# Order of the accumulating matmuls in the edge loop of a graph network: the edge-weight product moved from a stage of its own to the head of the gather stage, the source product to its tail

**Profiler page.** How to read it: one execution, slowest core, us unless ns; L and a number is a source line. 1 busy time by engine, 2 the same in 40 slices (tenths; PEclk the granted TensorE clock), 3 DMA queues, 4 the chain that set the end, 5 groups by cost and what they waited for, 6 DMA issues and landing times. The chain is left out here.

```text
span 10229.4 us, 321610 instructions
## 1 busy us (share of the span) xinstructions
PE 9496.5 (93%) x114216; PEld 8678.5 (85%) x115000; DVE 7689.9 (75%) x25057; ACT 4805.7 (47%) x9321; POOL 2444.9 (24%) x3828
## 2 busy tenths in 40 slices
PE   2999999999999998999899999968999999999997
PEld 1887888888888887999899999958999999999995
DVE  7999999999999998444455544436888888888884
ACT  1877877778777787000000000014555555555553
POOL 3555445554455443000000000001111111111110
PEclk9999999999999999999799999957999999999998
DMA  2322332223233233766477676634333333333332
GB/s 59 90 85 84 88 87 86 85 85 87 84 87 87 85 87 94 198 190 190 111 192 192 182 195 192 192 71 134 92 91 93 96 93 92 91 94 95 94 91 73
DMA packets 849623, 1149.21 MB, mean 112 GB/s; under 512 B 204300, under 2 KB 585462, under 8 KB 848004
## 3 DMA queue, kind: packets, MB, share of 16 engines
q1 hardware_dynamic: 818806, 1112.73, 39.1%
q0 software_dynamic: 28224, 26.62, 1.0%
q10 hardware_dynamic: 1840, 0.53, 0.0%
HBM read 777.40 MB, written 361.77 MB: 111 GB/s over the span
## 5 line engine op out<-in xcount | busy, mean ns | idle before, releaser
L811 ACT ACTIVATE RB<-PS 128x1024 fp8e4<-128x1024 f32 x2401 | 2438.7, 1024 | 558.0 <-PE PS L689 516.3
L570 POOL TENSOR_SCALAR OH<-iot,kd 128x102 bf16<-128x102 bf16 x3440 | 2008.0, 602 | 1817.7 <-DVE ddc L866 1781.9
L1912 POOL DMA_INDIRECT Qx<-tab_q,tidx x294 | 423.2, 1440 | 5476.9 <-DVE skt L1946 2895.3
L1187 PE MATMUL hp<-ACC,RG 128*128 128x193 bf16 (+1 forms) x19208 | 1635.0, 247 | 7.5 <-DMA RG<-adjT 7.5
L1187 PEld LDWEIGHTS hp<-ACC,RG 128*128 128x128 fp8e4 x19208 | 1620.7, 97 | 15.3 <-issue 8.1
L687 PE MATMUL PS<-OU 128*128 128x256 bf16 x4802 | 1198.1, 275 | 171.2 <-DVE OU L945 126.0
L945 DVE TENSOR_SCALAR OU<-iot,SBk 128x256 bf16<-128x256 bf16 x4802 | 1350.5, 281 | 0.0
L944 DVE TENSOR_SCALAR OU<-iot,SBk 128x128 bf16<-128x128 bf16 x4802 | 1202.0, 250 | 7.2 <-PE PS L689 7.0
L705 PE MATMUL HP<-T3a,RB 128*128 128x193 bf16 x9604 | 1202.9, 249 | 0.4 <-ACT RB L811 0.4
L689 PE MATMUL PS<-OU 128*128 128x128 bf16 x9604 | 1201.4, 220 | 0.0
L662 PE MATMUL S<-LH,OHf 128*102 128x256 f32 (+14 forms) x6860 | 1144.5, 314 | 0.5 <-DVE LH L896 0.5
(11 more groups left out here) (319 smaller groups left out, 16025.3 us busy)
## 6 DMA issues: line engine op xcount, KB each, us to landing
RG<-adjT SPq DMA_DIRECT2D x1372, 224.0 KB, 3.5
adj<-RB SPq DMA_DIRECT2D x343, 448.0 KB, 2.6
adjT<-RB SPq DMA_DIRECT2D x686, 224.0 KB, 3.4
RG<-adj SPq DMA_DIRECT2D x686, 224.0 KB, 3.5
sdb<-bk SPq DMA_DIRECT2D x196, 768.0 KB
sdb<-bk SPq DMA_DIRECT2D x98, 384.0 KB
sdb<-bk SPq DMA_DIRECT2D x98, 261.0 KB
WR<-wk SPq DMA_DIRECT2D x882, 9.0 KB
```

Of the source, the lines that this page charges most:

```text
L570: ins = e.tensor_scalar(OH[:, g * GT + k, :], iot1[:, 0:KEYS], kd[:, g * GT + k:g * GT + k + 1], None, ALU.is_equal)
L811: e.activation(RB[n % NSLOT][:, :, k, :], PS[u % 2][:, :].rearrange("p (a w) -> p a w", a=2), ACT.Copy, accum_out=gs[:, u:u + 1], saturate ...
L1187: ins = e.matmul(ps[b][:, h * W:(h + 1) * W], lhsT=RG[:, n, k_ * 256 + h * P:k_ * 256 + (h + 1) * P], rhs=tin3[:, n * 2 * PIECE + k_, 0:W] ...
```

**Timings so far.**

- median of 3 runs: 10231.15 us
- lowest and highest: 10226.83, 10234.35 us
- profiled execution, its own time: 10231.15 us
- span of its trace: 10229.4 us
- mean granted clock of TensorE: 0.969 of full speed
- TensorE busy in 8000 to 9000 us (edge loop): 983.92 us, granted clock 1.00
- TensorE weight loads there: 911.58 us
- VectorE there: 838.56 us
- ScalarE there: 528.81 us
- DMA engines there: 0.33 busy, 93 GB/s

**Task.**

```python
edge_in = jnp.concatenate([h[row], h[col], dist], axis=1)
e = jax.nn.silu(edge_in @ eW1 + eb1)
e = jax.nn.silu(e @ eW2 + eb2)
agg = jax.ops.segment_sum(e, row, num_segments=h.shape[0])
node_in = jnp.concatenate([h, agg], axis=1)
out = jax.nn.silu(node_in @ nW1 + nb1) @ nW2 + nb2
```

**Patch.**

`stage_w` is gone. Its matmul, which begins the sum in `pT` (start=True), is now the first of `stage_t` of the same group, one step later, and waits there for `l_y` of the group two before; its own wait for the loaded piece of `WR` is left out. The two matmuls with `Pb` move from the head of the sum to its end, and the second of them raises `l_p`. The matmuls, their number and their operands are the same.

```diff
--- before.py
+++ after.py
@@ -1839,27 +1839,19 @@
                         e.sem_inc(l_2, OFF)
                         e.sem_inc(l_a, OFF)
 
-                        def stage_w(i, g):
-
+                        def stage_t(i, g):
+
+                            q = block_of(g)
                             j, at = piece_of(g)
-                            if g % GPP == 0:
-                                e.wait_ge(l_rec[j], i * (2 * LR[j]) + (block_of(g) + 1) * LR[j])
-                            done(e, l_y, i, g - 2)
-                            e.matmul(pT[g % 2][:, :], lhsT=WB[:, :], rhs=WR[j][:, at:at + 512], start=True, stop=True)
-                            yield True
-
-                        def stage_t(i, g):
-
-                            q = block_of(g)
                             if g % GB9 == 0:
                                 e.wait_ge(l_sd[q], i * 16 + (16 if g >= 0 else 0))
                                 e.wait_ge(l_sk, i * 2 + (q + 1 if g >= 0 else q - 1))
                                 e.matmul(pS[:, 0:NTL], lhsT=skt[q][:, :], rhs=idb[:, 0:NTL], start=True, stop=True).then_inc(l_tr, 1)
                                 e.wait_ge(l_pl[q], i * 32 + (32 if g >= 0 else 0))
                             done(e, l_oh, i, g)
+                            done(e, l_y, i, g - 2)
                             o, S_, D_ = pT[g % 2], OsT[g % 2], OdT[g % 2]
-                            for c in range(2):
-                                e.matmul(o[:, :], lhsT=Pb[q][:, c, :], rhs=S_[:, :], start=False, stop=True, skip_group_check=True)
+                            e.matmul(o[:, :], lhsT=WB[:, :], rhs=WR[j][:, at:at + 512], start=True, stop=True)
                             for t, a, b in buckets_of(g):
                                 for h in range(2):
                                     v, n = column(2 * t + h)
@@ -1875,6 +1867,8 @@
                                     for c in range(3):
                                         ins = e.matmul(o[:, a:b], lhsT=Qx[q][:, t, c * HID:(c + 1) * HID], rhs=idb[:, 0:XT],
                                                        start=False, stop=True, skip_group_check=True)
+                            for c in range(2):
+                                ins = e.matmul(o[:, :], lhsT=Pb[q][:, c, :], rhs=S_[:, :], start=False, stop=True, skip_group_check=True)
                             ins.then_inc(l_p, 1)
                             yield True
 
@@ -1899,7 +1893,7 @@
                             ins.then_inc(l_a, 1)
                             yield True
 
-                        skewed(e, [[(1, stage_t)], [(0, stage_w)], [(2, stage_2)], [(4, stage_a)]], NGF, FTURNS, NGF - 3)
+                        skewed(e, [[(1, stage_t)], [(2, stage_2)], [(4, stage_a)]], NGF, FTURNS, NGF - 3)
 
                 @block.gpsimd
                 def _(e):
```

More of the change, by code:

```diff
@@ L1840, in _ @@
                         e.sem_inc(l_a, OFF)
-                        def stage_w(i, g):
-                            j, at = piece_of(g)
-                            if g % GPP == 0:
-                                e.wait_ge(l_rec[j], i * (2 * LR[j]) + (block_of(g) + 1) * LR[j])
-                            done(e, l_y, i, g - 2)
-                            e.matmul(pT[g % 2][:, :], lhsT=WB[:, :], rhs=WR[j][:, at:at + 512], start=True, stop=True)
-                            yield True
                         def stage_t(i, g):
                             q = block_of(g)
+                            j, at = piece_of(g)
                             if g % GB9 == 0:
```

**Forecast.** TensorE was taken to bound the edge loop; an exposed Pb load less 0.03 us given back was priced at net 0.06 us a group, 882 x 0.06 = 53 us on 10231, so 10280 us, range 10210 to 10340.

**Outcome.** Run time went up by 0.56%.

The changed kernel takes 10286.53 us (median of 4 runs, 10281.85 to 10298.33) against 10232.75 us for the kernel before: ratio 1.0056, 95% interval 1.0044 to 1.0068. It is slower by 54 us by the medians and 57 by the ratio, between 45 and 70 us by the interval.

What follows compares the result with a forecast made beforehand.

Steps and rivals of the forecast that it cites:

- TensorE's own time sets the pace: Loop of 882 groups, 3.5 us each: TensorE busy for 98%, ScalarE waiting for it, so TensorE's time per group moves the end.
- the exposed fp32 load: First Pb load behind a short matmul of 0.036 us: 0.075 us exposed, or 0.155 if it needs the whole 192 ns.
- 0.03 us come back: L1896's four matmuls ahead of W: each 0.03 us above half of W's 0.21 us; W's bf16 load should lose that once.
- all 882 groups lose alike: Whole edge loop: the same net loss of 0.06 us was taken for every group, 882 x 0.06 = 53 us.
- the net is 0.06 us: Per group, exposed Pb load less what is given back: net 0.045 to 0.125 us, of which 0.06 was taken.
- the gap of 0.27 us in the weight loads ahead of the first bf16 load stays: TensorE's issue gap of 0.27 us ahead of the first bf16 load was to stay, now before W.
- The other way that the prediction weighed: Issue gap's 0.05 us disappears and Pb load hides fully: saves 44 us, giving 10187 us; chance of faster 0.20.
- the later signal for the Silu falls in slack: Pb now raises ScalarE's signal; claimed to fall in slack, as the Silu's result is wanted nearly a period later.

**Why the prediction was right: one fp32 weight load a group lost its cover.**

The main cause: in the changed order the first of the two fp32 weight loads of Pb comes behind a short bf16 matmul, the last of those that gather the column products (42 in most groups). From the start of that load to its matmul it takes 108 ns, of which the short matmul covers 25; before, the load had the last of four 256-column fp32 matmuls ahead of it, and the fp32 load of the second linear layer had W, the 512-column bf16 matmul of the edge weights. The distance from the first Pb matmul to the next matmul after the pair went from 472 to 547 ns, and the group of 512 edges from 3463 to 3527 ns in the mean. A block of nine groups lost 580 ns, and 98 blocks x 580 ns = 57 us stand beside 54 us measured. With the same matmuls in one stage, in the order Pb, short ones, W, the kernel took 10226.53 us against 10222.97 before, ratio 0.9999: the order is all of it.

Point by point:

- That TensorE's own time sets the pace: right. Its busy time is 1000 of 1000 us in the middle of the loop after the change, it waits for no other engine, and ScalarE and VectorE wait for it (548 and 454 us in 2,600 us).
- That the exposed fp32 load costs 0.075 us if its matmul can start 0.11 us after it, 0.155 if it needs its whole 192 ns: the first held. The second Pb load follows the first by 108 ns, and the Pb pair costs 75 ns more. The short matmul ahead takes 25 ns and not the 36 of the prediction's average, so 83 ns are exposed. The 192 ns of the load's record are more than the matmul has to wait for. In the first group of each block this could be read before the change: there Pb stood behind a 36-column matmul and took 551 ns to the next one instead of 472.
- That 0.03 us come back, since the four 256-column matmuls would lose the part that an fp32 load adds behind them: this step failed. They take 558 to 563 ns to the start of W, and took 557 to 561 to the start of Pb; the last of the four alone takes 122 ns, and took 119. The load of W is not started during it: it comes 232 ns after the load ahead, where the fp32 load came after 118.
- That all 882 groups lose alike: this failed too, and it hid the step above. Seven of nine groups lost 69 to 87 ns, 80 in the mean. The first of a block gained 22: its fp32 load had been exposed before as well, and it now has one change from fp32 to bf16 less. The last lost 45, as the matmul ahead of its Pb is one of 116 columns, which covers 51 of the 108 ns. That makes 64 ns a group.
- That the net is 0.06 us: close to the 64 ns by luck. The exposed 0.075 less the 0.03 given back is 0.045 us, 40 us in all; the prediction took 0.06 from its range of 0.045 to 0.125 without a row for the difference. That nothing came back and that two of nine groups lost less are errors of opposite sign.
- That the gap of 0.27 us in the weight loads ahead of the first bf16 load stays: not in that size. It is the time in which a bf16 load is not started because an fp32 matmul runs. Behind the 512-column Pb it was 0.27 us; before W, behind a 256-column matmul, it is 232 - 190 ns, 0.04 us. This gave nothing back. The other way that the prediction weighed, that the gap costs TensorE 0.05 us and its end saves 44 us, fails on this: the 0.47 us of the Pb pair were two matmuls of 234 to 238 ns each, with no 0.05 us between them to be saved, and a group has one change from fp32 to bf16 before and after.
- That the later signal for the Silu falls in slack: right, and shown. With the Pb matmuls behind W, ending the sum later still, ScalarE waited 502 us for the sum and the kernel took 10208.30 us, ratio 0.9986. With Pb back ahead of the short matmuls but behind W, so that a short one ends the sum, it took 10304.26 us, ratio 1.0076: there the load of the second linear layer stood exposed, and its eight matmuls took 893 ns instead of 808.
- More of the cause gives more of the loss: with one Pb matmul moved into the middle of the short ones, so that two fp32 loads stand exposed, the kernel took 10349.66 us, ratio 1.0142 instead of 1.0056, and 84 ns more a group.

The 108 ns from the load of the first Pb matmul to that of the second can be held against a rule. The Trainium skill, on its page "TensorE: Matmul & The Clock Gate", section "LDWEIGHTS (loading the stationary operand)", gives a load as its columns divided by 1.2 ns, 107 ns for 128 columns by an estimate from it. This trace agrees for fp32, though the record of one such load runs 189 ns. In the same trace 128x128 bf16 loads followed one another every 25 ns behind matmuls of 16 columns. The Trainium skill says on the same page, in the section "Weight-path perf modes — Fast Weight Load (FWL) and DoubleRow", that a load of 128 columns in a type other than fp32 goes by a faster path that is switched on automatically; here too the trace agrees.

**What to carry to other kernels.**

In a stream of matmuls that is bound by TensorE, look at what stands ahead of every fp32 weight load: in these traces a load hides only behind the one matmul just ahead of it, so put a long matmul there, not the last of a row of short ones. Here that one place in the order was worth 80 ns in a group of 3,500 ns, and each further change from fp32 back to bf16 in a group went with about 20 ns, whereas the order in which the sum is made, its stage and the time of its signal were worth nothing by themselves. Price such a change by the distance from a load to the start of the next load, kind by kind and for each position in the loop, and look in the old trace for a place where the new neighbours already meet.

**What the runs showed of the hardware that was not expected.**

- A bf16 weight load was not started while an fp32 matmul ran: behind a 256-column one it came 232 to 235 ns after the load ahead (118 for an fp32 load in its place), behind a 512-column one 465 ns after (234 for an fp32 load). An fp32 load behind a bf16 matmul started 5 to 52 ns after the load ahead, about 2 ns after the start of that matmul.
- The start of a matmul's record can be too early, as it seems: that of the first Pb matmul behind a short one stood 23 ns after its load, with a duration of 478 ns instead of 397, whereas the next load came 108 ns after the load.
- One bf16 matmul of 128 columns more in each group, ahead of the exposed Pb load, cost 26 ns and not the 54 that a quarter of W's 216 ns makes, since most of it lay in the shadow of that load. It also brought stalls of 0.1 to 1.4 us, for which the trace names no other engine, at the start of every turn of the loop. Their cause stays open.
